# Layer-2 mixer: attention tiles and the state scan in one loop of 64 steps, with two decay banks

**Trace summary.** The page is one execution under the profiler, slowest core; times in us unless marked ns, Lnnn a source line. Parts: engine busy times, 40 slices in busy tenths (PEclk is TensorE's granted clock), DMA queues, the critical chain, the costliest instruction groups (busy, mean ns, idle before and its releaser), DMA issues. The chain is left out here.

```text
span 1041.7 us, 9882 instructions; the slowest of 8 cores (1037.4 to 1041.7 us)
## 1 busy us (share of the span) xinstructions
PE 603.4 (58%) x2670; PEld 327.3 (31%) x2670; DVE 693.1 (67%) x1943; ACT 422.0 (41%) x1052; POOL 269.2 (26%) x254
## 2 busy tenths in 40 slices
PE   4599578648347897577777765868882000000264
PEld 2467432227313232222222233436671000000154
DVE  4711454260386672999999964686546999999642
ACT  3243146414232555444434421444421666666012
POOL 0000000021003000899999931240000622210100
PEclk9699759859665799899999997789875555555555
DMA  9300400000006000577877800000000000000100
GB/s 281 101 1 1 140 22 1 1 0 2 1 21 189 18 1 1 132 208 214 196 206 190 213 5 0 1 0 1 1 2 0 1 1 0 1 1 1 41 1 10
DMA packets 23471, 57.37 MB, mean 55 GB/s; under 512 B 3308, under 2 KB 6264, under 8 KB 23288
## 3 DMA queue, kind: packets, MB, share of 16 engines
q1 hardware_dynamic: 23416, 56.75, 20.2%
HBM read 55.56 MB, written 0.79 MB: 54 GB/s over the span
## 5 line engine op out<-in xcount | busy, mean ns | idle before, releaser
L1385 POOL TENSOR_TENSOR L_W<-l2a_in_row,l2a_uT 128x512 f32<-128x512 f32 x128 | 159.7, 1279 | 53.8 <-DMA l2a_in_row<-l2a_row_store 53.8
L1599 DVE TENSOR_TENSOR_SCAN L_W<-psum,L_W 128x1024 f32<-128x1024 f32 x64 | 146.0, 2283 | 0.0
L1355 ACT ACTIVATE psum<-l2a_deltaT,side_by_side 128x511 f32<-128x511 f32 x128 | 83.1, 681 | 111.6 <-DVE L_W L1599 111.6
L1956 ACT ACTIVATE l3a_ring<-l3a_pre 128x32 f32<-128x32 f32 x512 | 105.7, 232 | 49.6 <-DVE l3a_pre L2005 49.6
L2005 DVE TENSOR_TENSOR_SCAN l3a_pre<-psum,l3a_ring 128x64 f32<-128x64 f32 x512 | 120.8, 278 | 5.1 <-POOL l3a_ring L1966 0.8
L1259 PE MATMUL psum<-l2a_products,ident 128*128 128x512 f32 x256 | 121.6, 598 | 0.0
L1942 PE MATMUL psum<-turned,l3a_xr 128*128 128x128 f32 x8 | 2.1, 441 | 157.5 <-DVE l3a_xr L2017 157.5
L1201 PE MATMUL psum<-l2a_grouped,l2a_three_hot 96*128 96x512 bf16 x102 | 33.8, 392 | 59.1 <-DVE l2a_products L1609 58.9
L1609 DVE TENSOR_TENSOR l2a_products<-L_W,psum 128x1024 f32<-128x1024 f32 (+1 forms) x64 | 62.7, 980 | 0.5 <-issue 0.5
L1966 POOL TENSOR_TENSOR l3a_ring<-l3a_x_in,side_by_side 128x256 f32<-128x256 f32 x64 | 39.2, 624 | 89.1 <-DVE l3a_pre L2005 78.2
L1259 PEld LDWEIGHTS psum<-l2a_products,ident 128*128 128x128 f32 x256 | 48.9, 193 | 38.0 <-issue 32.4
(11 more groups left out here) (539 smaller groups left out, 1279.2 us busy)
## 6 DMA issues: line engine op xcount, KB each, us to landing
l2a_in_row<-l2a_row_store SPq DMA_DIRECT2D x64, 512.0 KB, 4.9
l2a_out_row<-l2a_row_store SPq DMA_DIRECT2D x26, 256.0 KB, 5.9
side_by_side<-in_side_by_side_dram SPq DMA_DIRECT2D x1, 2321.0 KB
L_W<-in_L_ffn_W_dram SPq DMA_DIRECT2D x1, 2048.0 KB
L_W<-in_L_ffn_wi_dram SPq DMA_DIRECT2D x1, 2048.0 KB, 11.1
l0a_wmod<-in_L_wmod_dram SPq DMA_DIRECT2D x4, 384.0 KB, 8.0
l3b_mask<-_ffn_attention_mask_dram SPq DMA_DIRECT2D x1, 1024.0 KB, 6.4
turned<-in_turned_dram SPq DMA_DIRECT2D x1, 512.0 KB, 6.3
```

Of the source, the lines that this page charges most:

```text
L1355: nc.scalar.activation(decay[:, n % OUTS, 1:T], deltaT[:, 1:T], ACT.Exp, scale=w['L2_A'][:, n:n + 1]).then_inc(decay_ready, 1)
L1385: nc.gpsimd.tensor_tensor(inputs[:, n % INPUTS, :], in_row[:, p % LOADS_IN, n % 2, :], uT[:, :], ALU.mult)\
L1599: nc.vector.tensor_tensor_scan(state[p % STATES].rearrange(both), decay[:, rows, :].rearrange(both), inputs[:, at:at + 2, :].rearrange(bot ...
L1956: nc.scalar.activation(ring[:, (t + 1) % RING, own, 0], pre[:, own, 1], ACT.Tanh).then_inc(step_done[c], 1)
```

**Timings so far.**

- time, 3 runs: 1050.13 us median (1049.41 to 1083.14)
- profiled execution: 1043.57 us; span of its slowest core 1041.7 us
- busy in the span: PE 603.4 (58%), DVE 693.1 (67%), ACT 422.0 (41%), POOL 269.2 (26%) us
- 360 to 380 us (attention): PE 17.58, DVE 14.79, ACT 11.72, POOL 0.00 us busy; PE clock 1.00
- 380 to 400 us (attention): PE 18.00, DVE 10.68, ACT 11.23, POOL 0.00 us busy; PE clock 0.92
- 320 to 340 us (attention begins): PE 14.98, DVE 14.53 us busy; PE clock 0.50
- 520 to 560 us (scan): PE 29.14, DVE 40.00, ACT 16.50, POOL 38.29 us busy; PE clock 1.00
- one exponential of attention, ACT L1346: 597 ns; one decay, ACT L1355: 681 ns
- two matmuls of shifted scores, begin to begin at the full clock: 0.22 us each
- value product of four heads, L1234, at the full clock: 1.07 us
- GpSimd's multiplication for a shared pair, L1394: 1268 ns

**Computes.**

```python
# per sequence L=512 tokens, D=128, 16 heads of 8, 4 kv heads, N=128 states
scores = einsum('bhqd,bhkd->bhqk', q, k) / sqrt(hd)        # 16 heads, 512 x 512
attn = softmax(scores, axis=-1)
attn_out = einsum('bhqk,bhkd->bhqd', attn, v).reshape(B, L, D) @ Wo
...
def step(h, inputs):                                       # h: [B, D, N]
    dt, bt, ct, xt = inputs
    dA = exp(dt[:, :, None] * A)                           # "decay"
    h = dA * h + dt[:, :, None] * bt[:, None, :] * xt[:, :, None]
    y = sum(h * ct[:, None, :], axis=-1)
    return h, y
_, ys = scan(step, h0, seq)                                # over the 512 tokens
ssm_out = (ys.transpose(1, 0, 2) + x * Dp) @ Wout
x1 = x + 0.5 * attn_out + 0.5 * ssm_out
```

**Modification.** The two loops become one of 64 steps, one per pair of states; step p below 47 holds attention tiles 2p and 2p+1. Row maxima are taken in the first 32 steps, exponentials from step 9 to step 40. Banks are dealt out anew: one for scores instead of two, one for shifted scores instead of two, two for decays instead of four, one or two for the output rows. The pairs 0 to 31 are all in `SHARED`, and of the others the same as before (45 in all). Above pair 32 the pair's scan is cut in two scans of 512. The exponentials get a tile of their own.

```diff
+    steps, t = [], 0
+    for p in range(PAIRS):
+        n = 2
+        steps.append([i for i in range(t, t + n) if i < ITERATIONS])
+        t += n
+    busy = len([step for step in steps if step and step[0] < TILES])
+    SHARED = [p for p in range(PAIRS) if p < busy or p % 5 in (1, 3)]
...
-    decay = m.psum[:, 0:OUTS, :]
-    out_rows, att_bank, total = m.psum[:, 4:6, :], m.bank[6], m.bank[7]
+    decay = m.psum[:, 0:2, :]
+    score_bank, shifted_bank, total = m.bank[3], m.bank[2], m.bank[7]
+    value_bank = [m.bank[6 - g % 2] for g in range(KV)]
+    def out_rows(p):
+        return m.psum[:, 4:5, :] if p in SHARED else m.psum[:, 3:5, :]
+    def by_row(p):
+        return p > busy
...
 # TensorE
+    def scores(t):
+        if t:
+            pe.wait_ge(top_ready, t)
+        nc.tensor.matmul(score_bank[:, :], ...).then_inc(scores_made, 1)
...
-            if u >= 2:
-                pe.wait_ge(exps_ready, u - 1)
+            if u:
+                pe.wait_ge(exps_ready, u)
...
+    scores(0)
+    spread_out(0)
+    for p, step in enumerate(steps):
+        if step:
+            scores(step[0] + 1)
+            attend(step[0])
+        if p + 1 < PAIRS:
+            spread_out(p + 1)
+        for t in step[1:]:
+            scores(t + 1)
+            attend(t)
+        if p:
+            add(p - 1)
...
 # ScalarE
+    def decays(p):
+        for i in range(2):
+            n = 2 * p + i
+            if p:
+                act.wait_ge(scanned, 2 * (p - 1) + (i + 1 if by_row(p - 1) else 2))
+            nc.scalar.activation(decay[:, i, 1:T], deltaT[:, 1:T], ACT.Exp, ...).then_inc(decay_ready, 1)
+    decays(0)
+    for p, step in enumerate(steps):
+        if p + 1 < PAIRS:
+            decays(p + 1)
+        for u in [t - LAG for t in step if 0 <= t - LAG < TILES]:
+            ...
+            act.wait_ge(shifted_made, u + 1)
+            nc.scalar.activation(exps[:, u % SLOTS, :], shifted_bank[:, :], ACT.Exp, ...)
...
 # GpSimd: inputs three pairs ahead, product of the pair just scanned
+    for p in range(3):
+        make_inputs(p)
+    for p in range(PAIRS):
+        if p in SHARED:
+            ...   # products[..., 1, :] = state * out_row
+        if p + 3 < PAIRS:
+            make_inputs(p + 3)
...
 # VectorE
+    parts = [slice(0, 1), slice(1, 2)] if by_row(p) else [slice(0, 2)]
+    for rows in parts:
+        dve.wait_ge(input_ready, 2 * p + rows.stop)
+        dve.wait_ge(decay_ready, 2 * p + rows.stop)
+        nc.vector.tensor_tensor_scan(...).then_inc(scanned, rows.stop - rows.start)
...
     scan(0)
-    for p in range(PAIRS):
-        if p + 1 < PAIRS:
-            scan(p + 1)
-        read_out(p)
+    for p, step in enumerate(steps):
+        if step:
+            highest(step[0])
+        read_out(p)
+        for t in step[1:]:
+            highest(t)
+        for t in step:
+            attend(t)
+        if p + 1 < PAIRS:
+            scan(p + 1)
```

More of the change, by code:

```diff
@@ L1075, in layer2_mixer @@
     SUMMED, STATES, LOADS_IN, ROWS_OUT, INPUTS = 4, 4, 4, 3, 8
-    SHARED = [p for p in range(PAIRS) if p % 5 in (1, 3)]
     SLOTS = 2 * REP
+    ITERATIONS = TILES + LAG + 11
+    steps, t = [], 0
[3 more added lines that the diff above has]
+        t += n
+    assert t >= ITERATIONS
+    busy = len([step for step in steps if step and step[0] < TILES])
+    SHARED = [p for p in range(PAIRS) if p < busy or p % 5 in (1, 3)]
     w, cols = m.w, m.cols
@@ L1136, in layer2_mixer @@
                  for half in (w['L1_wi'][:, :, :], w['L1_wo'][:, :, :, :].rearrange("p e c k -> p e (c k)"))]
-        exps = spent[0]
+        exps = sb("exps", [P, SLOTS, T])
         t1, t2 = (spent[0][:, i, 0:NT * QK * HD // 2].rearrange("p (j h d) -> p j h d", j=NT, h=QK) for i in (0, 2))
@@ L1202, in spread, with attend @@
                                             grouped[:, n // GROUP, :], start=True, stop=True)
-                for t in range(TILES + LAG + SET):
+                def scores(t):
+                    if t >= TILES:
+                        return
+                    h, j = divmod(t, NT)
+                    if t:
+                        pe.wait_ge(top_ready, t)
+                    nc.tensor.matmul(score_bank[:, :], q_turned[0:USED, h, j * P:(j + 1) * P], k_turned[0:USED, h // REP, :],
+                                     start=True, stop=True).then_inc(scores_made, 1)
+                def attend(t):
                     u = t - LAG
@@ L1208, in _ @@
                         pe.wait_ge(shift_ready, g + 1)
+                        if g >= 2:
+                            pe.wait_ge(heads_ready, g - 1)
                         for j in range(NT):
-                            ins = nc.tensor.matmul(bank[6][:, j * P:(j + 1) * P], shift[:, j, :, :].rearrange("p h k -> p (h k)"),
+                            ins = nc.tensor.matmul(value_bank[g][:, j * P:(j + 1) * P], shift[:, j, :, :].rearrange("p h k -> p (h k)"),
                                                    identb[:, :], start=True, stop=True)
                         ins.then_inc(shift_turned, 1)
[L1213 to L1218, removed]
                     if 0 <= u < TILES:
@@ L1222, in _ @@
                             pe.wait_ge(shift_copied, g + 1)
-                        if u >= 2:
-                            pe.wait_ge(exps_ready, u - 1)
-                        nc.tensor.matmul(bank[2 + u % 2][:, :], k_turned[0:USED, g, c * P:(c + 1) * P], q_turned[0:USED, g * REP + r, :],
+                        if u:
+                            pe.wait_ge(exps_ready, u)
+                        nc.tensor.matmul(shifted_bank[:, :], k_turned[0:USED, g, c * P:(c + 1) * P], q_turned[0:USED, g * REP + r, :],
                                          start=True, stop=False)
-                        nc.tensor.matmul(bank[2 + u % 2][:, :], bc(own_rows[:, g * REP + r:g * REP + r + 1], [P, P]),
+                        nc.tensor.matmul(shifted_bank[:, :], bc(own_rows[:, g * REP + r:g * REP + r + 1], [P, P]),
                                          shift_rows[:, g % 2, :], start=False, stop=True).then_inc(shifted_made, 1)
@@ L1233, in _ @@
                         for r in range(REP):
-                            ins = nc.tensor.matmul(bank[4 + g % 2][32 * r:32 * r + 32, :], v_ones[:, c, g, :],
+                            ins = nc.tensor.matmul(value_bank[g][32 * r:32 * r + 32, :], v_ones[:, c, g, :],
                                                    exps[:, (q * REP + r) % SLOTS, :], start=(c == 0), stop=(c == NT - 1),
@@ L1237, in _ @@
                         ins.then_inc(pv_made, 1)
-                    if u >= SET and u % SET == 5:
+                    if u >= SET and u % SET == 7:
                         g = u // SET - 1
                         pe.wait_ge(pv_copied, g + 1)
-                        if g >= 1:
-                            pe.wait_ge(heads_ready, g)
                         for j in range(NT):
-                            ins = nc.tensor.transpose(bank[7][:, j * P:(j + 1) * P], attended[:, j * P:(j + 1) * P], m.ident[:, :])
+                            ins = nc.tensor.transpose(value_bank[g][:, j * P:(j + 1) * P], attended[:, j * P:(j + 1) * P], m.ident[:, :])
                         ins.then_inc(pv_turned, 1)
@@ L1249, in spread_out @@
                         pe.wait_ge(read, p)
+                    if p not in SHARED:
+                        pe.wait_ge(top_ready, TILES)
+                    rows = out_rows(p)
                     for i in range(1 if p in SHARED else 2):
-                        ins = spread(2 * p + i, out_rows[:, i, :])
+                        ins = spread(2 * p + i, rows[:, i, :])
                     ins.then_inc(out_spread, 1)
@@ L1261, in add @@
                     ins.then_inc(summed, 1)
-                behind = SUMMED - 2
+                scores(0)
                 pe.wait_ge(rows_grouped, 16 * PARTS * N // GROUP)
-                pe.wait_ge(pv_copied, KV)
                 spread_out(0)
-                pe.wait_ge(heads_ready, KV)
[L1268 to L1276, removed]
+                for p, step in enumerate(steps):
[9 more added lines that the diff above has]
+                        add(p - 1)
+                pe.wait_ge(heads_ready, KV)
+                for j in range(NT):
+                    ins = nc.tensor.transpose(value_bank[0][:, j * P:(j + 1) * P], att[:, j, :], m.ident[:, :])
+                ins.then_inc(att_turned, 1)
+                add(PAIRS - 1)
                 pe.wait_ge(attT_ready, 1)
@@ L1337, in _ @@
                     nc.scalar.activation(turned, bank[0][0:USED, :], ACT.Copy).then_inc(part_copied[0], 1)
[L1338 to L1355, removed]
+                for i in range(2):
+                    act.wait_ge(part_copied[i], QK // 2)
@@ new lines, in _ @@
+                nc.scalar.activation(decay[:, :, 0], m.ones[:, 0:2], ACT.Copy, scale=0.0)
+                def decays(p):
+                    for i in range(2):
+                        n = 2 * p + i
+                        if p:
```

(100 more changed lines are left out.)

**Predicted.** Attention was taken as bound by round trips, the scan by VectorE with GpSimd close behind. 254 us of work plus waits of 10 and 6 us made a 270 us stretch instead of 287, and 1.5 us more: 1031 us, 1017 to 1049.

**After the run.** The kernel now needs 1.3% less time.

| | before | after |
|---|---|---|
| time, median of 4 | 1050.64 us | 1035.97 us (1034.77 to 1036.15) |
| ratio | | 0.9868, 95% interval 0.9845 to 0.9891 |
| profiled execution, and span of its slowest core | 1043.57, 1041.7 us | 1035.93, 1034.2 us |
| the stretch, from the last turned query to the last read-out | 287.5 us | 275.2 us |
| from the last read-out to VectorE's use of the sum | 4.85 us | 3.10 us |

A forecast was written before the change was run, and what follows sets the result against it.

The forecast's parts named there:

- 16.6 us of the idle time: First 85 us of the stretch, attention: VectorE waits 16.6 us for scores while GpSimd is idle.
- the last sum runs one pair behind and not two: End of the sum: running one pair behind instead of two gives 1.5 us more.
- 254 us of VectorE's work: Merged stretch: full steps 138 us, last 32 steps 105, splitting, copies and normalising about 11, if nothing waits.
- 16 us of waits: Merged loop: 0.3 us a step for the first 32 (10 us), 0.2 us for the last 32 (6 us).
- What bound the kernel: Stretch of 286.8 us: first 85 us bound by attention's round trips, other 200 us by VectorE, GpSimd close behind.
- VectorE's work in one row: Merged steps: scan 2.28, one-row read-out 0.66, two maxima 1.38 us in the first 32; last 32 take 105 us.
- Splitting the maxima, copies and normalising: VectorE in the merged stretch: splitting maxima into parts, copies and normalising of heads add about 11 us.
- Decays for the next pair: Merged steps: decays for the next pair take 1.36 us and fit beside the maxima and the read-out.
- The way to the other side: Single banks chain the engines, TensorE drops to the low clock, a full step takes 6 us: 1078 us; slower 0.12.

**Why the prediction was right, and where a term was off.**

Forecast were 1031 us and a gain of 19 us, with a chance of 0.48 that the change stays within 2% and 0.40 that it gives more; measured were 1035.97 us and 14.7 us, ratio 0.9868. The main cause of the gain is that VectorE's idle time in attention was filled. In the stretch from attention's last preparation to the last read-out (VectorE's multiplication of a pair's states by its output rows) its busy time stayed near 250 us (249 before, 251 after), its idle time fell from 38 to 24 us, and the stretch fell from 287.5 to 275.2 us. The forecast had named 16.6 us of the idle time, the waits for scores; 18.5 us more stood before the copying and normalising of heads, and all of that is gone. 1.75 us more came from the end, where the last sum runs one pair behind and not two.

The forecast's sum was 254 us of VectorE's work and 16 us of waits, 270 us; measured were 251 and 24, 275 us. The work came out near its forecast partly by luck: one term was about 11 us too high and another about 7 us too low.

- *What bound the kernel*: attention by round trips with VectorE and GpSimd idle, the scan by VectorE with GpSimd close behind. Right. GpSimd's idle time was needed for part of the gain: with the longer list of shared pairs put into the kernel before, GpSimd became the limit of the scan, VectorE waited 24.0 us for inputs, and the kernel took 1066.5 us instead of 1045.1 on the same chip. It is the smaller part: in the merged loop with the old list the stretch was 278.0 us, so 9.5 of the 12.3 us were there without the longer list.
- *VectorE's work in one row: 4.3 us for a full step (a scan, a one-row read-out and two maxima), 138 us for 32 of them, and 105 us for the last 32 steps*. The operations are the right ones, but the full steps were priced too high: one without a wait takes 3.98 us, 127 us for 32, since records of one engine overlap by some 0.1 us each. The late steps take 2.97 us (one row read out) or 3.50 (two), which is 105 us.
- *Splitting the maxima, copies and normalising add about 11 us*. This term was mis-sized: the rows of the changed kernel add up to 17.8 us. I took the small operations on 128x16 maxima at their old 0.2 us. Beside GpSimd's work the first two of each set took about 0.75 and 1.20 us, in the last set two more took 1.16 and 1.19, and each ended within 0.1 us of a GpSimd operation's end: 12.9 us for all 24 instead of 4.6. With GpSimd held back for 2.2 us in these four steps alone, they took 0.17 and 0.20 us again, the stretch was 264.5 us, and the kernel took 1024.8 us, ratio 0.9800 instead of 0.9868: half as much again as the change itself had gained. The Trainium skill, page "SBUF — State Buffer", section "Who interferes with whom", says that a copy, cast or tensor_scalar in a two-port mode and a GpSimd instruction exclude each other for the whole of an instruction, and that tensor_reduce never contends on trn2. The traces agree: the casts waited, while row maxima beside GpSimd's work kept their 0.67 us.
- *16 us of waits from single banks and in-order programs*. The mechanism was right, the size short: 24 us. 10.5 us stand before maxima, where scores are issued behind the value product and the sum, or where TensorE sums at its low clock after standing idle for 4.3 us. 5.5 us stand before the one-row scans, whose decays come behind exponentials. 3.0 us, which I had not counted, are VectorE's wait at the start for the first decays, with a load of ScalarE's table of 1.28 us in it. The other 5 us are gaps of 0.4 us and less. With half of TensorE's sums left out of 41 steps, the kernel took 1023.7 us, so that half of the sums is worth 7 to 8 us.
- *Decays for the next pair fit beside maxima and read-out*. Right in the full steps; in the last 32 they fit only because each row is scanned by itself. With whole pairs scanned there, the waits for decays rose from 8.5 to 13.2 us, the stretch to 283.8 us, and the kernel took 1043.9 us, ratio 0.9954: two decay banks without that split would have kept 5 of the 14 us.
- *The way to the other side*, single banks that chain the engines at the low clock, with 6 us for a full step and 1078 us in all: it did not come. TensorE's granted clock was 0.83 to 1.00 in each 20 us from 340 us to the end of the stretch, and dipped to 0.50 for some microseconds behind the splitting.

One size stays open: with the 19 extra read-out rows given back to VectorE (their second row multiplied by the first row's factors), the stretch grew by 2.0 to 6.6 us, depending on the core, and the measured time by 9 us with an interval from 3 to 15.

**What to carry to other kernels.**

Two independent stages that leave the same engine idle in turn can be merged, and the most that this can give is the idle time: add up the slowest engine's operations at their pitch, then look for what stands behind one another in the other engines' fixed orders. An engine that runs beside another stage for the first time can change the cost of small operations there (24 of them went from 4.6 to 12.9 us here); price them from a place in the trace where that neighbour is busy. A wait put on the neighbour, where it has slack, can gain time: 2.2 us of waiting in four steps shortened the stretch by 10.7 us.

**What the runs showed of the hardware that I had not expected.**

- A VectorE cast of 128x16 elements takes 0.20 us alone and up to 1.21 us beside a GpSimd multiplication of 128x512 (1.27 us); it ends with it. An operation on two 128x16 tiles in SBUF took 1.16 us there instead of 0.18. Row maxima and scans with an input in PSUM kept their 0.67 and 2.28 us beside the same multiplications.
- One such stall reaches further: TensorE, with nothing to do for 4.3 us, fell from 2.4 to 1.2 GHz, as this view of the windows of the changed kernel's core 5 shows (us, busy us of PE, PEld, DVE, ACT and POOL, then TensorE's granted clock, DMA share, GB/s). Four matmuls of the sum took 3.73 us there instead of 1.88.

```profile
362.00:368.00 6.00, 2.22 (x6) 0.80 (x5) 5.22 (x9) 0.00 (x0) 2.31 (x2) 1.00 0.85 195
368.00:371.00 3.00, 2.13 (x8) 0.87 (x8) 2.89 (x5) 1.30 (x2) 2.88 (x3) 0.59 0.20 70
371.00:375.00 4.00, 4.00 (x7) 1.47 (x7) 2.39 (x3) 1.81 (x3) 3.57 (x4) 0.50 0.70 140
375.00:380.00 5.00, 4.69 (x16) 1.51 (x13) 4.91 (x6) 3.02 (x5) 3.01 (x3) 0.97 0.91 128
```

- Two scans of 128x512 take 2.33 us together, one of 128x1024 takes 2.28: cutting a scan in two costs 0.05 us.
